# Pieces of 128 rows between large units, gates at steps 31 to 33, and receptance inputs mixed ahead of their projection

## The chip, the core and the metric

The kernel runs on one core of a Trainium2 chip. The metric is the device time of one execution in microseconds (us), the median of three runs. Five engines work side by side and meet at semaphores: TensorE (PE), VectorE (DVE), ScalarE (ACT), GpSimd (POOL), and SyncE (SP), which only issues DMAs.

## The reference, cut to what matters

`x` is 16 sequences of 512 tokens with 128 channels. Two branches read the normalized `xn`; their product is added to `x`.

```python
xn = layernorm(x)
# branch 1: linear recurrence of 16 heads of 8 channels
xx = shift_by_one_token(xn) - xn
r = (xn + xx * maa_r) @ Wr.T + br          # receptance
k = (xn + xx * maa_k) @ Wk.T + bk
v = (xn + xx * maa_v) @ Wv.T + bv
s = wkv(r, k, v, decay, faaaa) @ Wo.T + bo
# branch 2: mixture of experts, 8 experts of width 512, two per token
probs = softmax(xn @ gate_W.T); top2 = top_k(probs, 2)
routed = sum over the two e of probs[e] * ((silu(xn @ w1_e[e]) * (xn @ w3_e[e])) @ w2_e[e])
shared = ((silu(xn @ w1_s) * (xn @ w3_s)) @ w2_s) / 8      # all tokens
out = x + s * silu(0.5 * shared + 0.5 * routed)
```

## The kernel before

All matrix work runs on pairs of half-precision numbers: a value is a high half plus a low remainder, and a product is three matmuls (high with high, high with low, low with high).

**Stages.** First the rows are normalized, transposed and split into `xh` and `xl`. Then one long pipeline of *steps* does the experts; beside it run the routing, the splitting of the experts' weights and, later, the projections of r and k. Last comes the recurrence with the output.

**Units and steps.** `order` is a list of units: 16 shared ones (512 tokens each), 25 wide ones (512 sorted rows of one expert) and 21 narrow ones (256 sorted rows). Eight shared units come first, then two narrow, then the wide ones with a shared one here and there, then the other 19 narrow ones. A shared or wide unit has four steps, one for each 128 of the expert's 512 hidden channels; a narrow unit has two steps, each with 256 rows and two groups of 128 channels. That makes 206 steps. The sorted rows lie in blocks of 256: POOL gathers a block with two indirect DMAs (`pool_sorted`), SP transposes it (`sp_turn`, asked for at the first step of the unit before it), and POOL scatters the results with two more (`pool_scatter`).

**One step i on each engine**, in the order of its queue:
- PE: `pe_up(i)`, lines 1586 to 1588, both up projections into two PSUM banks; it waits for the product of step i-2. Then `pe_down(i - 3)`, lines 1613 to 1615, twelve matmuls of 128 columns. Then a piece of a projection, if one is due (`pe_part`, line 1634).
- ACT: `act_up(i)` (L819, silu of a bank), the copy-out of a unit that has ended (`act_down`), `act_part(i - 1)` (L855), then `act_split(i)` (L823, a half-precision copy of the product).
- DVE: `dve_up(i)` (L1256, the product with the other bank), then what is due of weight splits, gates (`dve_gates`, L1240 to L1248) and masks (L1278 and others), then `dve_split(i)` (L1260, the remainder after the copy of L823), then `dve_part(i - 2)` (L1270).

Steps 0 to 23 are computed in full precision, without L823 and L1260.

**Pieces.** r and k are each projected in 16 pieces of 512 columns. Since a mixed input is a sum of two terms, the present and the previous token, a piece is six matmuls with two premixed weight matrices. `part_at` puts piece n at step 75 + 4n, the r pieces first. ACT adds the bias, DVE makes a decayed copy, and SP stores both (`sp_part(n)`, three steps behind, in SP's one queue with `sp_turn`).

**Expert of a unit.** PE loads the address of a unit's expert into a register (`pe_expert`), and each `weights` call of a routed unit adds an offset to it by a register operation of PE's sequencer.

Of the kernel before, what the change touches and what calls it, by code (L numbers as in the profile page):

```python
# [12 lines left out]
P = 128  # L13
# [23 lines left out]
def constants(routed):  # L37
# [16 lines left out]
        "units": np.repeat(UNIT * np.arange(routed)[None, :], P, 0),  # L54
        "ones": np.ones((P, 1)),
        "eps": np.full((P, 1), 1e-5),
        "count": np.repeat(np.arange(max(P, 2 * routed))[None, :], P, 0),
        "token": (p[:, None] + 1 + P * np.arange(16)[None, :])[:, None, :] * np.array([1, -1])[None, :, None],
        "pad": p[:, None] + 1 + UNIT * (routed - EXPERTS + 1),
# [10 lines left out]
def build(nc, nb, x, decay, per_head, maa, wT, bias, bias_rows, gateT, w1e, w3e, w2e, w1s, w3s, w2s, const, out):  # L70
# [3 lines left out]
    ROUTED = 2 * NTOK // UNIT + EXPERTS - 1  # L74
    WIDES = (2 * NTOK - EXPERTS * (WIDE - 1) + WIDE - 1) // WIDE
    NARROWS = ROUTED - 2 * WIDES
# [4 lines left out]
    FULLS, RESTS = NTOK // WIDE, (2 * NTOK - WIDE * WIDES) // UNIT  # L81
# [7 lines left out]
    with ctx:  # L89
# [82 lines left out]
        w2full = sb("w2full", [P, WIDTH])  # L172
# [43 lines left out]
        eun = late([P, WIDES + NARROWS, EXPERTS - 1])  # L216
        eidf = sb("eidf", [P, WIDES + NARROWS])
        eid = sb("eid", [P, WIDES + NARROWS], I32)

# [10 lines left out]
        ws32r = early([P, 2, P])  # L230
# [18 lines left out]


# [52 lines left out]
        EARLY_NARROWS = 2  # L303
        sorted_units = [("narrow", i) for i in range(EARLY_NARROWS)] + [("wide", i) for i in range(WIDES)]
        sorted_units += [("narrow", i) for i in range(EARLY_NARROWS, NARROWS)]
        order = [("shared", i) for i in range(FIRST)]
        blocks_of, block_at, blocks_done = {}, [], 0
        for kind, i in sorted_units:
            v = len(order)
            blocks = [2 * i, 2 * i + 1] if kind == "wide" else [2 * WIDES + i]  # L310
            blocks_of[v] = range(len(block_at), len(block_at) + len(blocks))
            block_at += blocks
            order.append((kind, i))
            for m in range(MIXED):
                if len(block_at) - len(blocks) < (m + 1) * ROUTED // (MIXED + 1) <= len(block_at):
                    order.append(("shared", FIRST + m))
        unit_of = {q: v for v in blocks_of for q in blocks_of[v]}
        LAG = 3
        steps = [(v, j) for v in range(NU) for j in range(2 if order[v][0] == "narrow" else 4)]
# [110 lines left out]

        LATE_STEP = 72
        R_PARTS, PARTS = NA, 2 * NA
        PART_STEP = 75

        def part_at(i):
            n, r = divmod(i - PART_STEP, 4)
            return n if r == 0 and 0 <= n < PARTS else None
# [218 lines left out]
        def pool_program(e):  # L656
# [16 lines left out]

            def pool_sorted(q):
# [20 lines left out]
            def pool_state0():  # L695
                G.wait_ge(sem["w_hi"], 3 * (EXPERTS + 1))
                G.wait_ge(sem["w_lo"], 3 * (EXPERTS + 1))
                G.memset(st[0], 0.0).then_inc(sem["ready"], 1)
# [52 lines left out]
            for b in range(nb):  # L751
                pool_norm(b)
            for q in range(ROUTED + SCATTER_LAG):
# [24 lines left out]
        def act_program(e):  # L778
# [24 lines left out]
            def act_split_w(k, part):  # L803
# [3 lines left out]
                if (e, part) == (FREE_EXPERTS, 0):  # L807
                    A.wait_ge(sem["decays"], 4)
                    A.wait_ge(sem["mixes"], 6)
# [37 lines left out]
            def act_part(n):  # L847
# [7 lines left out]
                A.activation(rbuf[:, n % 2, :], psum[7], ACT.Identity, bias=brs[:, col:col + 1]).then_inc(sem["part_out"], 1)  # L855

# [128 lines left out]
        def dve_program(e):  # L985
# [22 lines left out]
            def dve_r_weights(step):  # L1008

                if step == 0:  # L1010
# [4 lines left out]
                    V.tensor_scalar(ws32r[:, 0, :], w32r[:, :], omx[:, 0:1], SW, ALU.mult, ALU.mult).then_inc(sem["mixes"], 1)  # L1015
                    V.tensor_scalar(ws32r[:, 1, :], w32r[:, :], mx[:, 0:1], SW, ALU.mult, ALU.mult).then_inc(sem["mixes"], 1)
                if step == 1:
                    V.wait_ge(sem["mixes"], 4)
                    V.tensor_copy(wph[:, 0:4:3, :], ws32r[:, :, :]).then_inc(sem["mixes"], 1)
                    V.wait_ge(sem["mixes"], 5)  # L1020
                    V.tensor_tensor(wpl[:, 0:4:3, :], ws32r[:, :, :], wph[:, 0:4:3, :], ALU.subtract).then_inc(sem["mixes"], 1)
# [72 lines left out]
            def dve_fulls():  # L1094
# [7 lines left out]
                                rep_mid(C("units")[:, 2:2 * FULLS + 2:2], EXPERTS), ALU.is_ge).then_inc(sem["route"], 1)  # L1102
# [25 lines left out]
            def dve_starts():  # L1128

                V.wait_ge(sem["route"], ROUTE_CHOSEN + 10)  # L1130
                V.tensor_scalar(start[:, :], narrow_to[:, 0:EXPERTS], float(UNIT), float(WIDE * WIDES), ALU.mult, ALU.add).then_inc(sem["route"], 1)
# [94 lines left out]
            def dve_unit_experts():  # L1226

                for to, some in ((wide_to, slice(0, WIDES)), (narrow_to, slice(WIDES, WIDES + NARROWS))):
# [8 lines left out]
            def dve_gates():  # L1237

                V.wait_ge(sem["exps"], 1)
                V.tensor_reduce(zsum[:, :], exps[:, :, :], AX, ALU.add).then_inc(sem["gate_step"], 1)  # L1240
                V.tensor_tensor(marked[:, :, :], exps[:, :, :], oh[1][:, :, :], ALU.mult).then_inc(sem["gate_step"], 1)
                V.wait_ge(sem["gate_step"], 2)
                V.tensor_reduce(top[1][:, :], marked[:, :, :], AX, ALU.add).then_inc(sem["gate_step"], 1)
                V.reciprocal(zsum[:, :], zsum[:, :]).then_inc(sem["gate_step"], 1)
                V.wait_ge(sem["gate_step"], 4)
                V.tensor_scalar(zsum[:, :], zsum[:, :], 0.5 / SW / SW, None, ALU.mult).then_inc(sem["gates"], 1)
                V.wait_ge(sem["gates"], 1)
                V.tensor_tensor(pick[:, :], top[1][:, :], zsum[:, :], ALU.mult).then_inc(sem["gates"], 1)  # L1248
# [13 lines left out]
            def dve_part(n):  # L1262
                w = wb if n < R_PARTS else wk
                V.wait_ge(sem["part_out"], n + 1)
                if n == 0:
                    V.wait_ge(sem["hot_used"], NHOTS)
                    V.wait_ge(sem["mixes"], 7)
                if n >= 2:
# [3 lines left out]
                                rep_mid(w[:, :], WIDE // Q), ALU.mult).then_inc(sem["part_decayed"], 1)  # L1272

# [135 lines left out]
            for i in range(NS):  # L1409
# [16 lines left out]
                if i == EXACT:  # L1426
                    dve_gates()
# [61 lines left out]
        def pe_program(e):  # L1489
# [51 lines left out]
            def weights(v, part, c):  # L1541
# [4 lines left out]
                d = bass.ds(expert_at[v] + at, P)  # L1546
                return wh[:, d], wl[:, d]

            def pe_expert(v):
                kind, i = order[v]  # L1550
                if v == FIRST:
                    T.wait_ge(sem["unit_experts"], 1)
                col = i if kind == "wide" else WIDES + i
                expert_at[v] = T.value_load(eid[0:1, col:col + 1], min_val=0, max_val=(EXPERTS - 1) * EW)

            def columns(i):
# [4 lines left out]
                return [(2 * j + c, c * UNIT, UNIT) for c in range(2)]  # L1561

            def pe_up(i):
# [4 lines left out]
                if routed(v):  # L1568
# [7 lines left out]
                    mh, ml = [sx[:, q:q + len(blocks), :, h, :].rearrange("p q t d -> p (q t) d") for h in range(2)]  # L1576
                else:
# [4 lines left out]
                for part in range(2):  # L1582
                    for c, at, n in columns(i):
                        a, b = weights(v, part, c)
# [6 lines left out]
            def pe_down(i, load):  # L1591
# [235 lines left out]
```

## Time and profile before

| | us |
|---|---|
| median of three runs (696.44 to 696.83) | 696.73 |
| the profiled execution | 694.17 |
| its span in the trace | 692.3 |
| product of step 29 to product of the last step, 205 | 390.9 |

In the profile a row is a group of instructions of one line of the kernel, an engine and a tile. Busy shares are means over stages with different limits, so a row is read in its stage. A time in square brackets in a timeline is how long the engine sat idle ahead of the instruction, and whom it waited for. Matmul ends are modelled; distances between matmul starts are measured.

### The profile page before, as it was taken

The page shows a single profiled execution, that of the slowest core. Times are in us where ns is not written, and L with a number is a line of the kernel's source. Part 1 is how long each engine was busy: PE and PEld are TensorE (multiplying, and loading weights), DVE is VectorE, ACT ScalarE, POOL GpSimd, SP SyncE. Part 2 cuts the span into 40 slices and gives each one's busy share as a digit, 9 for nine tenths or more (in the row PEclk, how much of TensorE's full clock was granted, in tenths as well). Part 3 has the DMA queues.
Part 4 walks back from the last instruction along what each step waited for, and adds up shares of the span by engine and source line. Part 5 has one row for each costly group of instructions (what it writes and reads, how often), then busy time and mean ns, then how long its engine had stood idle before and what let it go on. Part 6 is the DMA issues. An engine that isn't in the chain of part 4 may idle for free.

```text
span 692.3 us, 21757 instructions
## 1 busy us (share of the span) xinstructions
PE 641.6 (93%) x8298; PEld 442.5 (64%) x8298; DVE 519.4 (75%) x977; ACT 462.4 (67%) x904; POOL 435.5 (63%) x493
## 2 busy tenths in 40 slices
PE   1879997899999999999999999999996999999992
PEld 1546674666666656666566667887884777777671
DVE  6889999666668786666666665666664999999996
ACT  3974895566666666666666665566665888898872
POOL 4900004457777777776767767676555688888873
PEclk9999999999999999999999999999999999999997
DMA  9976944423323455545443455454735477778752
GB/s 238 209 184 153 205 116 128 79 54 81 81 75 88 116 132 154 155 134 117 128 138 118 129 156 127 115 142 121 120 110 175 150 222 225 229 225 240 220 157 62
DMA packets 145174, 100.49 MB, mean 145 GB/s; under 512 B 67442, under 2 KB 121844, under 8 KB 145076
## 3 DMA queue, kind: packets, MB, share of 16 engines
q1 hardware_dynamic: 135988, 80.47, 44.1%
q0 software_dynamic: 9088, 18.63, 10.6%
q8 instruction: 71, 1.16, 0.7%
q14 instruction: 27, 0.22, 0.1%
HBM read 51.08 MB, written 34.47 MB: 124 GB/s over the span
## 4 chain that ended last, share of the span: by engine, by line
PE 73%; DVE 12%; ACT 4%; DMA 3%; POOL 3%; issue 3%; SPq 1%; POOLq 0%; DVEq 0%; ACTq 0%
PE banks L1586 11%; PE banks L1588 11%; PE banks L1587 11%; PE banks L1634 6%; PE banks L1613 5%; PE banks L1615 5%; PE banks L1614 5%; PE banks L1730 3%; PE banks L1710 3%; PE banks L1659 3%; DVE hidden L1256 2%; POOL hidden L718 2%; PE banks L1538 2%; DVE ffn L1029 1%; PE banks L1674 1%
## 5 line engine op out<-in xcount | busy, mean ns | idle before, releaser
L682 POOL DMA_INDIRECT srows<-normed_rows,source x142 | 143.0, 1007 | 131.0 <-DVE source L1213 73.8
L1260 DVE TENSOR_TENSOR hidden<-hidden 128x512 f16<-128x512 f32 x182 | 125.9, 692 | 117.3 <-ACT hidden L823 116.4
L823 ACT CAST hidden<-hidden 128x512 f16<-128x512 f32 x182 | 112.5, 618 | 127.3 <-DVE hidden L1256 126.4
L1256 DVE TENSOR_TENSOR hidden<-hidden,banks 128x512 f32<-128x512 f32 x206 | 140.1, 680 | 19.4 <-ACT hidden L819 18.7
L819 ACT ACTIVATE hidden<-banks 128x512 f32<-128x512 f32 x206 | 122.2, 594 | 38.1 <-PE banks L1588 37.9
L1613 PE MATMUL banks<-wwords,hidden 128*128 (+1 forms) x728 | 131.8, 219 | 1.5 <-DVE hidden L1260 1.4
L1614 PE MATMUL banks<-wwords,hidden 128*128 (+1 forms) x728 | 131.7, 219 | 0.0
L1615 PE MATMUL banks<-wwords,hidden 128*128 (+1 forms) x728 | 131.6, 219 | 0.0
L1586 PE MATMUL banks<-sx,wwords 128*128 128x512 f16 (+1 forms) x368 | 121.6, 330 | 1.7 <-DMA sx<-srows 1.7
L1588 PE MATMUL banks<-sx,wwords 128*128 128x512 f16 (+1 forms) x368 | 121.6, 330 | 0.0
L1587 PE MATMUL banks<-sx,wwords 128*128 128x512 f16 (+1 forms) x368 | 121.6, 330 | 0.0
L692 POOL DMA_INDIRECT expert_rows<-ybuf,dest x72 | 75.4, 1048 | 42.6 <-issue 19.2
L692 POOL DMA_INDIRECT expert_rows<-rows,dest x70 | 72.6, 1037 | 26.8 <-issue 18.9
L1613 PEld LDWEIGHTS banks<-wwords,hidden 128*128 128x128 f16 x728 | 71.3, 98 | 18.8 <-issue 2.0
L1614 PEld LDWEIGHTS banks<-wwords,hidden 128*128 128x128 f16 x728 | 71.3, 98 | 16.9 <-issue 0.3
L1341 DVE TENSOR_TENSOR wwords<-banks,wmat 128x1024 f32<-128x1024 f32 x64 | 75.2, 1217 | 9.0 <-PE banks L1710 8.7
L1615 PEld LDWEIGHTS banks<-wwords,hidden 128*128 128x128 f16 x728 | 71.4, 98 | 0.0
L1359 DVE SCALAR_TENSOR_TENSOR hidden<-banks,cst,hidden 128x256 f32<-128x256 f32 x128 | 61.4, 481 | 4.1 <-ACT hidden L887 1.2
L1586 PE MATMUL banks<-xh,wwords 128*128 128x512 f16 x128 | 49.8, 389 | 9.0 <-DVE hidden L1256 8.8
L1588 PEld LDWEIGHTS banks<-sx,wwords 128*128 x368 | 36.0, 98 | 25.5
L1587 PE MATMUL banks<-xl,wwords 128*128 128x512 f16 x128 | 49.5, 387 | 0.0
L1588 PE MATMUL banks<-xh,wwords 128*128 128x512 f16 x128 | 49.4, 386 | 0.0
(216 smaller groups left out, 1311.6 us busy)
## 6 DMA issues: line engine op xcount, KB each, us to landing
rows<-x SPq DMA_DIRECT2D x32, 256.0 KB, 5.0
rows<-expert_rows SPq DMA_DIRECT2D x32, 256.0 KB, 3.6
r_rows<-rows SPq DMA_DIRECT2D x16, 256.0 KB, 2.5
rd_rows<-rows SPq DMA_DIRECT2D x16, 256.0 KB, 2.4
stage<-r_rows SPq DMA_DIRECT2D x16, 256.0 KB, 3.7
k_rows<-rows SPq DMA_DIRECT2D x16, 256.0 KB, 2.4
kd_rows<-rows SPq DMA_DIRECT2D x16, 256.0 KB, 2.4
rows<-k_rows SPq DMA_DIRECT2D x16, 256.0 KB, 3.4
```

The costliest lines, as they stand in the source:

```text
L682: G.indirect_dma_start(srows[:, q % NXB, t, :, :].rearrange("p h d -> p (h d)"), None, rows_in, bass.IndirectOffsetOnAxis(source[:, at:at ...
L692: G.indirect_dma_start(rows_out, bass.IndirectOffsetOnAxis(dest[:, at:at + 1], 0), ring_of(q)[:, t, :], None).then_inc(sem[f"y_stored{q % ...
L819: A.activation(sg[:, i % 2, :], psum[2 * (i % 2)][:, :], ACT.Silu, scale=1.0 / SW).then_inc(sem["silu"], 1)
L823: A.copy(guh[:, i % 4, :], gu[:, i % 2, :]).then_inc(sem["gu_hi"], 1)
L1256: V.tensor_tensor(exact_gu[i % 4] if exact(i) else gu[:, i % 2, :], sg[:, i % 2, :], psum[2 * (i % 2) + 1][:, :], ALU.mult).then_inc(sem[" ...
L1260: V.tensor_tensor(gul[:, i % 4, :], gu[:, i % 2, :], guh[:, i % 4, :], ALU.subtract).then_inc(sem["gu_lo"], 1)
L1586: T.matmul(o, a, mh, start=True, stop=False)
L1587: T.matmul(o, a, ml, start=False, stop=False)
L1588: k = T.matmul(o, b, mh, start=False, stop=True)
L1613: T.matmul(o, guh[:, i % 4, s], a, start=(j == 0 and n == 0), stop=False)
L1614: T.matmul(o, guh[:, i % 4, s], b, start=False, stop=False)
L1615: k = T.matmul(o, gul[:, i % 4, s], a, start=False, stop=last)
```

## The change

**Rows in pieces of 128.** What is left of an expert behind its wide units is cut into pieces of 128 rows rather than 256: 35 pieces (`HALVES`) in 18 narrow units of two, 68 blocks in all. A step of a narrow unit now takes one piece through all four groups of 128 channels: 24 up matmuls of 128 columns and 12 down matmuls. Each piece has an expert of its own, whose address is loaded during an earlier step of a wide or shared unit (`loads_at`). There are 199 steps.

**Order.** Behind the first eight shared units come nine groups: a narrow unit, a shared one (none in the first group), a narrow one, three wide ones (four in the eighth group, none in the last).

**Gates.** POOL copies the exponentials to another tile, and `dve_gates` is cut into three parts at steps 31, 32 and 33; it was whole at step 24.

**Receptance.** The input of an r piece is mixed first: DVE adds `xh` and `xl` (`dve_xsum`), ACT scales the previous token (`act_previous`), DVE adds the scaled present one (`dve_mix`), ACT copies to half precision (`act_mix_high`), and DVE takes the remainder (`dve_mix_low`). PE then needs three matmuls for the piece. The r pieces stand at steps 40 + 6n, the k pieces, unchanged, at 134 + 4n.

The diff, cut to its core (the sorting's constants, buffer names and index changes are left out):

```diff
+    HALVES = (2 * NTOK - WIDE * WIDES + EXPERTS * (P - 1)) // P
+    NARROWS = (HALVES + 1) // 2
+    ROUTED = 2 * WIDES + NARROWS
...
+        for m in range(TRIOS):
+            between = range(m * MIXED // TRIOS, (m + 1) * MIXED // TRIOS)
+            order += [("narrow", 2 * m)] + [("shared", FIRST + i) for i in between] + [("narrow", 2 * m + 1)]
+            order += [("wide", i) for i in range(m * WIDES // (TRIOS - 1), min((m + 1) * WIDES // (TRIOS - 1), WIDES))]
...
+        steps = [(v, j) for v in range(NU)
+                 for j in range(min(2, HALVES - 2 * order[v][1]) if order[v][0] == "narrow" else 4)]
...
+        R_STEP, R_EVERY = 40, 6
+        K_STEP, K_EVERY = 134, 4
...
@@ ACT, step i
                     if part_at(i - 1) is not None:
                         act_part(part_at(i - 1))
+                    if mixed_at(i + 2) is not None:
+                        act_mix_high(mixed_at(i + 2))
                     if not exact(i):
                         act_split(i)
+                    if mixed_at(i + 4) is not None:
+                        act_previous(mixed_at(i + 4))
...
@@ DVE, step i
                 if i == EXACT:
-                    dve_gates()
+                    V.wait_ge(sem["exps"], 2)
+                if GATE_STEP <= i < GATE_STEP + 3:
+                    dve_gates(i - GATE_STEP)
...
                 if not exact(i):
                     dve_split(i)
+                if mixed_at(i + 5) is not None:
+                    dve_xsum(mixed_at(i + 5))
+                if mixed_at(i + 3) is not None:
+                    dve_mix(mixed_at(i + 3))
+                if mixed_at(i + 1) is not None:
+                    dve_mix_low(mixed_at(i + 1))
                 if part_at(i - 2) is not None:
                     dve_part(part_at(i - 2))
...
+            def dve_xsum(u):
...
+                V.tensor_tensor(xsum[:, :, :], h, l, ALU.add).then_inc(sem["xsum"], 1)
+            def dve_mix(n):
+                V.wait_ge(sem["mix_prev"], n + 1)
+                V.scalar_tensor_tensor(m, xsum[:, :, 1:P + 1], omx[:, 0:1], m, ALU.mult, ALU.add).then_inc(sem["mixed"], 1)
+            def dve_mix_low(n):
+                V.wait_ge(sem["mix_hi"], n + 1)
+                if n >= 1:
+                    V.wait_ge(sem["part"], n)
+                V.tensor_tensor(mix_lo[:, :], mixed[:, :], mix_hi[:, :], ALU.subtract).then_inc(sem["mix_lo"], 1)
...
@@ PE
             def columns(i):
                 v, j = steps[i]
                 if wide(v):
                     return [(j, 0, WIDE)]
-                return [(2 * j + c, c * UNIT, UNIT) for c in range(2)]
+                return [(c, c * P, P) for c in range(FC)]
...
             def pe_part(n):
+                if n < R_PARTS:
+                    T.wait_ge(sem["mix_lo"], n + 1)
+                    T.matmul(psum[7], wph[:, 0, :], mix_hi[:, :], start=True, stop=False)
+                    T.matmul(psum[7], wph[:, 0, :], mix_lo[:, :], start=False, stop=False)
+                    T.matmul(psum[7], wpl[:, 0, :], mix_hi[:, :], start=False, stop=True).then_inc(sem["part"], 1)
+                    return
```

## Rows read from the trace of the kernel before

**Rows 1.** The page: busy us, share of the span, instructions of each engine.
```profile
PE 641.6 (93%) x8298; PEld 442.5 (64%) x8298; DVE 519.4 (75%) x977; ACT 462.4 (67%) x904; POOL 435.5 (63%) x493
```

**Rows 2.** Busy time by stretch: length, PE, PEld, DVE, ACT, POOL, clock, DMA share, GB/s.
```profile
42.00:129.00 87.00, 76.78 (x542) 52.32 (x540) 81.03 (x166) 58.02 (x99) 11.48 (x11) 0.98 0.68 154
129.00:212.00 83.00, 82.83 (x781) 54.95 (x779) 54.35 (x86) 52.13 (x96) 57.15 (x57) 1.00 0.29 71
212.00:520.00 308.00, 306.02 (x2840) 209.11 (x2838) 202.95 (x321) 194.14 (x342) 217.82 (x213) 1.00 0.49 128
```

**Rows 3.** Timeline of DVE, 283 to 293 us: start, length, line, operation, idle ahead.
```profile
283.78 0.68 DVE L1256 TENSOR_TENSOR hidden<-hidden,banks 128x512 f32<-128x512 f32 x1
...
286.43 0.69 DVE L1256 TENSOR_TENSOR hidden<-hidden,banks 128x512 f32<-128x512 f32 x1 [0.59 <-ACT hidden L819]
287.80 0.69 DVE L1260 TENSOR_TENSOR hidden<-hidden 128x512 f16<-128x512 f32 x1 [0.68 <-ACT hidden L823]
288.40 0.68 DVE L1256 TENSOR_TENSOR hidden<-hidden,banks 128x512 f32<-128x512 f32 x1
289.77 0.69 DVE L1260 TENSOR_TENSOR hidden<-hidden 128x512 f16<-128x512 f32 x1 [0.69 <-ACT hidden L823]
290.38 0.68 DVE L1270 TENSOR_TENSOR rows<-rows,wb 128x512 f32<-128x512 f32 x1
290.98 0.68 DVE L1256 TENSOR_TENSOR hidden<-hidden,banks 128x512 f32<-128x512 f32 x1
...
292.95 0.68 DVE L1256 TENSOR_TENSOR hidden<-hidden,banks 128x512 f32<-128x512 f32 x1
```

**Rows 4.** Timeline of ACT in the same stretch.
```profile
285.80 0.60 ACT L819 ACTIVATE hidden<-banks 128x512 f32<-128x512 f32 x1 [0.69 <-PE banks L1588]
286.29 0.68 ACT L855 ACTIVATE rows<-banks,brs 128x512 f32<-128x512 f32 x1
```

**Rows 5.** Timeline of PE there: first up, first down, next step's first up matmul.
```profile
284.30 0.38 PE L1586 MATMUL banks<-sx,wwords 128*128 128x512 f16 x1
...
285.60 0.22 PE L1613 MATMUL banks<-wwords,hidden 128*128 x1
...
286.27 0.38 PE L1586 MATMUL banks<-sx,wwords 128*128 128x512 f16 x1
```

**Rows 6.** Timeline of DVE at step 24: first and last of the six gate operations.
```profile
111.60 0.68 DVE L1240 TENSOR_REDUCE zsum<-hidden 128x64 f32<-128x512 f32 x1
...
114.32 0.23 DVE L1248 TENSOR_TENSOR pick<-top,zsum 128x64 f32<-128x64 f32 x1
```

**Rows 7.** Timeline of PE: its longest wait within the steps.
```profile
117.00 0.61 PE L1586 MATMUL banks<-xh,wwords 128*128 128x512 f16 x1 [3.79 <-DVE hidden L1256]
```

**Rows 8.** Timeline of DVE at step 72, with a mask ahead of the split.
```profile
213.60 0.68 DVE L1256 TENSOR_TENSOR hidden<-hidden,banks 128x512 f32<-128x512 f32 x1
214.20 1.22 DVE L1278 TENSOR_TENSOR wmat<-wmat,cst 128x1024 f32<-128x1024 f32 x1
...
215.94 0.68 DVE L1256 TENSOR_TENSOR hidden<-hidden,banks 128x512 f32<-128x512 f32 x1
```

**Rows 9.** Line 1586, 135.4 to 136.3 us (narrow step): ns min/median/max, first and last start.
```profile
L1586 PEldq FUSED_REGOPS  x4: 42/46/46, 135.5 to 136.2; - x4
...
L1586 PE MATMUL banks<-sx,wwords x3: 272/272/273, 135.6 to 136.3; 128*128 128x256 f16 x3
```

**Rows 10.** Timeline of DVE: products of step 29 and of the last step, 205.
```profile
128.75 0.68 DVE L1256 TENSOR_TENSOR hidden<-hidden,banks 128x512 f32<-128x512 f32 x1
...
519.69 0.68 DVE L1256 TENSOR_TENSOR hidden<-hidden,banks 128x512 f32<-128x512 f32 x1
```

**Rows 11.** Waits of PE: total us, times, longest.
```profile
PE banks L1586 <- DMA sx<-srows: 1.7, 1, 1.7
```

**Rows 12.** Groups by line and shape: busy us, mean ns, idle before.
```profile
L895 ACT ACTIVATE wwords<-stage,cst 128x512 f32<-128x512 f32 x64 | 42.3, 713 | 0.0
...
L1052 DVE SCALAR_TENSOR_TENSOR wwords<-stage,wwords 128x512 f16<-128x512 f32 x27 | 18.1, 684 | 5.5 <-ACT wwords L811 5.5
```

More of the change, by code:

```diff
@@ L34, with constants @@
 CONST = {}
-def constants(routed):
+def constants(ntok):
     p = np.arange(P)
@@ L248, in build @@
         minus_one = f2
+        take = carve(stage[:, :, :].rearrange("p a b -> p (a b)"))
+        mixed = take([P, 512])
+        mix_hi, mix_lo = [take([P, 512], F16) for i in range(2)]
         take = carve(rows[:, :, :].rearrange("p a b -> p (a b)"))
@@ L697, in pool_state0 @@
                 G.wait_ge(sem["w_lo"], 3 * (EXPERTS + 1))
+                G.wait_ge(sem["part"], R_PARTS)
                 G.memset(st[0], 0.0).then_inc(sem["ready"], 1)
@@ L1545, in weights, with pe_expert @@
                     return wh[:, at:at + P], wl[:, at:at + P]
-                d = bass.ds(expert_at[v] + at, P)
+                d = bass.ds(expert_at[half_of(i)] + at, P)
                 return wh[:, d], wl[:, d]
-            def pe_expert(v):
-                kind, i = order[v]
-                if v == FIRST:
+            needs = [i for i in range(NS) if routed(steps[i][0]) and (i == 0 or half_of(i) != half_of(i - 1))]
+            loads_at = {}
+            for i in reversed(needs):
+                free = [k for k in range(FIRST_STEPS - 4, i) if wide(steps[k][0]) and len(loads_at.get(k, [])) < 1 + (k < FIRST_STEPS)]
+                loads_at.setdefault(free[-1], []).insert(0, i)
+            def pe_expert(i):
+                v, j = half_of(i)
+                if not expert_at:
                     T.wait_ge(sem["unit_experts"], 1)
-                col = i if kind == "wide" else WIDES + i
-                expert_at[v] = T.value_load(eid[0:1, col:col + 1], min_val=0, max_val=(EXPERTS - 1) * EW)
+                col = index(v) if wide(v) else WIDES + 2 * index(v) + j
+                expert_at[v, j] = T.value_load(eid[0:1, col:col + 1], min_val=0, max_val=(EXPERTS - 1) * EW)
             def columns(i):
@@ L1576, in pe_up @@
                     mh, ml = [sx[:, q:q + len(blocks), :, h, :].rearrange("p q t d -> p (q t) d") for h in range(2)]
+                    if not wide(v):
+                        mh, ml = [sx[:, q, j, h, :] for h in range(2)]
                 else:
@@ L1589, in pe_up, with pe_down @@
                 k.then_inc(sem["up"], 1)
-            def pe_down(i, load):
+            def pe_down(i, loads):
                 v, j = steps[i]
@@ L1600, in pe_down @@
                     T.wait_ge(sem["y_out"], v - 1)
-                parts = [(c, at, t) for c, at, n in columns(i) for t in range(n // P)]
+                parts = [(c, at, t if wide(v) else j) for c, at, n in columns(i) for t in range(n // P)]
                 for n, (c, at, t) in enumerate(parts):
-                    if t == 0:
-                        a, b = weights(v, 2, c)
-                    if n == len(parts) // 2 and load is not None:
-                        pe_expert(load)
+                    if n == 0 or not wide(v):
+                        a, b = weights(i, 2, c)
+                    if n == len(parts) // 2:
+                        for step in loads:
+                            pe_expert(step)
                     o = psum[4 + v % 2][:, t * P:(t + 1) * P]
-                    s = slice(at + t * P, at + (t + 1) * P)
+                    s = slice(t * P, (t + 1) * P) if wide(v) else slice(at, at + P)
                     last = last_step_of(i) and n == len(parts) - 1
@@ L1773, in pe_program @@
                 if i >= LAG and i != EXACT + 2:
-                    load = steps[i][0] + 1 if i < NS and last_step_of(i) and routed(steps[i][0] + 1) else None
-                    pe_down(i - LAG, load)
+                    pe_down(i - LAG, loads_at.get(i, []))
                 for n in hots(i - HOT_FIRST - HOT_LAG):
```

145 lines of the change are left out of this document (90 added, 55 removed).

## The prediction

> **What bounds the kernel now.** I read the busy shares first [rows 1]: TensorE (PE) 93%, VectorE (DVE) 75%, ScalarE (ACT) 67%. They invite the reading that only PE matters. The busy time by stretch [rows 2] shows where that share comes from: from 42 to 129 us DVE is busier than PE (81.0 of 87.0 us); from 129 to 520 us PE has no idle to speak of, at a granted clock of 1.00. The stretch to 520 us is a pipeline of 206 steps, and the change rewrites it, so I read one of its cycles engine by engine.
>
> PE [rows 5]: the up phase of a step is six matmuls of 512 columns, 284.30 to 285.60, 1.30 us; the down phase is twelve of 128 columns, 285.60 to 286.27, 0.67 us, or 55.6 ns each. A step costs PE 1.965 us.
>
> DVE [rows 3]: L1256 (the product, "up"), then a wait of 0.68 us for ACT's half-precision copy L823, then L1260 (the remainder, "split"), then at once the next L1256. Two products stand 1.97 us apart (286.43, 288.40). This is a closed ring of DVE, ACT, DVE, since split i waits for ACT's copy of product i, and product i+1 is queued behind split i on DVE. **The ring takes 1.974 us and PE 1.965: they are level.** What stands behind the split lengthens the ring: with `dve_part` there (L1270, 290.38) the products are 2.58 us apart (288.40, 290.98), 0.605 us more, although DVE idles 0.68 us in each step. What stands ahead of the split is hidden as far as that wait goes: a mask of 1.22 us (L1278) makes a step 2.34 us instead of 1.97, so it costs 0.36 [rows 8].
>
> Where pieces are projected the ring has room. Four steps with one piece take 9.17 us (283.78 to 292.95) [rows 3]: PE's 4 x 1.965 plus 1.31 for the piece's six matmuls, 0.22 each. There ACT waits for PE (L819 at 285.80, 0.69 us) [rows 4]. The ring needs only 4 x 1.974 + 0.605 = 8.50. So PE bounds the steps from 75 on, and PE and ring together the steps before.
>
> **The change part by part.** The profiled run took 694.17 us (span 692.3), the median of three runs is 696.73. I sum against the profile and add the difference to the median.
>
> *Fewer rows.* 42 half-steps of 256 rows become 35 steps of 128 rows; 206 steps become 199. All step kinds cost the ring 1.974, so seven steps save 13.8 us. PE's narrow step has 24 up matmuls of 128 columns instead of 12 of 256: 24 x 55.6 = 1.33 us, 2.00 with the down phase, 0.04 more than before. Fewer blocks (68 for 71) spare POOL twelve indirect DMAs, which PE hardly waits for.
>
> *Receptance pieces.* Sixteen pieces lose three matmuls each, 16 x 0.65 = 10.5 us of PE. In exchange each brings three DVE operations (`dve_xsum`, `dve_mix`, `dve_mix_low`) and two ACT operations (`act_previous`, `act_mix_high`). All three on DVE stand behind the split, as `dve_part` does. No row shows the new operations. The nearest, three-operand L1052 and the multiply L895, take 0.68 and 0.71 us [rows 12]. I take 0.605 of ring time each, that of `dve_part`; the lower bound is half of it for the sum of two half-precision rows, the upper 0.7. The Trainium skill, "VectorE: DVE Perf Modes", Mode 2x_1P, lets two 16-bit elements go per cycle only if they are adjacent and 4-byte aligned; this operand begins at an odd column, so by the page it is not halved (no run here shows it).
>
> One period of six steps: xsum, mix and low each lengthen one step by 0.605; `act_previous` stands between a copy and the next silu, and delays that step by about 0.6, but `dve_part` of the piece before falls into the same gap, so the two cost 0.605 together. `act_mix_high` goes ahead of the copy, in ACT's wait. Then a new wait: PE's piece needs `dve_mix_low` of the step before, which DVE reaches late, and the next up phase is queued behind that piece. From the start of low: 0.71 to its end, 0.65 for the piece, 1.30 for the up phase, 0.20 to the silu (285.60 to 285.80), 0.63 to the product (285.80 to 286.43) [rows 3 to 5], 3.49 in all; DVE itself would be there in 0.605 + 1.974 = 2.58. The product is 0.9 late. Period: 6 x 1.974 + 4 x 0.605 + 0.9 = **15.2 us**, where PE needs 12.4 and so idles. The matmuls removed buy nothing there.
>
> *Gates.* Six operations leave DVE at step 24 (111.60 to 114.55) [rows 6], 2.9 us during which PE waits (its 3.79 us end at 117.00 with the product of step 25) [rows 7]. Late next is the weight splitting, whose loads are issued when DVE frees the stage and so move along: I take 2.8, bounds 1.5 to 2.9. At steps 31 to 33 they stand ahead of the split; two pairs of about 1.2 us cost 0.36 to 0.6 each, as the mask does, together 1.0; the last pair is hidden.
>
> *The wait for x rows.* SP issues the transposes of the next unit and, in the same queue, waits for `dve_part` to store a piece. A wide unit behind a two-step narrow one gets its two transposes late. Such a wait appears once now, 1.7 us [rows 11]. In the new order it can fall on steps 136, 156, 176; I take 1.2 each, bounds 0 and 3.
>
> *PE's register operations.* A routed step computes a weight address twice per three matmuls. In a narrow step four of them (L1586) start between 135.5 and 136.2, so one group takes about 0.25 us to issue while its three matmuls take 0.33 [rows 9]. With 128 columns the three take 0.167, so issuing (8 x 0.25 = 2.0 us) outlasts the up phase (1.33). The queue ahead and the ring cover most of it: I take 1.5 us in all; the lower bound is 0, the upper 0.65 for each of the 13 narrow steps behind step 131, 8.5. The Trainium skill, "TensorE: Matmul & The Clock Gate", Back-to-back issue gap, gives about 81 ns per matmul for weight-load and matmul pairs of 128 columns. By that the up phase would be 1.94 us, much as by the issue time; the trace has 55.6 ns.
>
> *Sum.* Now, from the product of step 29 to the last: 128.75 to 519.69, **390.9 us** [rows 10]. After: steps 29 to 35, 6 x 1.974 + 1.0 = 12.8. Steps 35 to 131, 16 x 15.2 = 243.2, plus 1.8 for the masks and bias operations, hitherto partly hidden: 245.0. The other 67 steps, bound by PE: 67 x 1.965 + 16 x 1.31 + 13 x 0.04 = 153.1, plus 3.6 and 1.5: 158.2. Together 416.0, 25.1 more; less 2.8 at step 24: 22.3 more. 694.2 + 22.3 = 716.5 in the profile, **719 us** as a median. What follows the steps is unchanged, as are, within 0.5 us, the prologue and the one-hot columns (136 for 142).
>
> **The rivals.** *PE stays the bound* and DVE does the new work in its waits. Then matmuls count: 42 x 1.965 - 35 x 2.00 = 12.5, 10.5 for pieces, 1.8 for gates net, so 24.8 less: 672 us. Place: the 0.68 us wait ahead of L1260. It decides only if the new operations fit ahead of the split; in their queue order they can't, and L1270 costs 0.605 today [rows 3]. Chance 0.06.
> *Cheaper additions*: PE's wait for low is absorbed, or the sum runs at half: period 14.0 to 14.3, so 14 to 19 us less, about 703. Against it: DVE is the late one in every link of that chain. 0.16.
> *Issue bound*: register operations cost their upper bound and the first four narrow steps 0.65 each: 8.5 + 2.6 - 1.5, about 729. For it: the even spacing in [rows 9]; against it: PE's queue runs ahead. 0.12.
> *Late rows*: the transposes cost 3 us at five places: 719 + 11, 730. 0.10.
> *No change*, new and saved cancel: no mechanism gives it; 0.02.
>
> **How the numbers follow.** The forecast of 719 has 0.54, with a range of its own from 711 to 727. To hold 8 in 10 the range reaches 703 below and 732 above, leaving out the faster case and the ends of the others. A difference of 0.2% is about what a measurement here can tell from none. Faster by more: 0.06; within: 0.02; slower: 0.92.
>
> **What would show it.** Right: products about 2.5 us apart on average in steps 35 to 131, one or two of each six at 1.97; DVE's L1256 waiting for ACT little, PE idle some 2.8 us per six steps with L1256 or the low part as releaser; steps behind 134 in the old cycle of 9.17 us per four; the 3.79 us wait at step 24 gone. Wrong: PE without idle there, or a shorter period, means that the additions are hidden and the first rival holds; narrow steps far above 2.6 us with PE waiting for nothing mean the issue bound.

## The result, and the profile after

| | before | after |
|---|---|---|
| median of 10 runs, us | 695.72 (692.12 to 697.87) | 723.40 (719.6 to 726.5) |
| ratio to before | | 1.040, 95% interval 1.037 to 1.043 |
| profiled execution, its span, us | 694.17, 692.3 | 722.85, 721.0 |

The kernel became 4.0% slower; 719 was forecast. In the spans the loss is 28.7 us, against 22.3 forecast. It is read from the starts of the products (L1298 now, L1256 in [rows 10]):

| stretch, by products | forecast | after | miss |
|---|---|---|---|
| start to step 29 (before: 128.75) | 125.95 | 124.77 | -1.2 |
| 29 to 35 | 12.8 | 12.48 | -0.3 |
| 35 to 131 (receptance pieces) | 245.0 | 250.64 | +5.6 |
| 131 to the last, 198 | 158.2 | 159.85 | +1.65 |
| behind the last (before: 172.61) | 172.61 | 173.26 | +0.65 |

The page of the kernel after: busy time by engine, and the chain of work that ended last, by engine.

```profile
PE 637.5 (88%) x8502; PEld 437.7 (61%) x8502; DVE 540.4 (75%) x1010; ACT 472.5 (66%) x919; POOL 423.9 (59%) x482
...
PE 43%; DVE 24%; ACT 14%; issue 10%; DMA 4%; POOL 3%; SPq 1%; DVEq 0%; POOLq 0%; ACTq 0%
```

DVE's busy time grew by 21.0 us [rows 1], yet its share of the span is the same 75%: reading shares, nothing happened to DVE. PE, with 4 us less to do, fell from 93% to 88%. The stretches say where (columns as in [rows 2]):

```profile
124.77:137.25 12.48, 12.41 (x174) 10.59 (x173) 10.23 (x21) 7.66 (x14) 6.05 (x7) 1.00 0.23 59
137.25:387.89 250.64, 214.51 (x2105) 142.88 (x2104) 172.63 (x276) 151.00 (x269) 157.83 (x154) 0.99 0.36 96
387.89:547.74 159.85, 156.62 (x1549) 104.82 (x1546) 98.40 (x152) 98.09 (x171) 102.84 (x101) 0.99 0.45 125
```

In the 250.64 us of the receptance pieces **no engine is full**: PE 86%, DVE 69%, ACT 60%. What bounds there is a chain that goes from engine to engine. One period of six steps on DVE (timeline, to be set beside [rows 3]):

```profile
185.79 0.68 DVE L1298 TENSOR_TENSOR hidden<-hidden,banks 128x512 f32<-128x512 f32 x1
...
187.76 0.68 DVE L1312 TENSOR_TENSOR rows<-rows,wb 128x512 f32<-128x512 f32 x1
188.37 0.68 DVE L1298 TENSOR_TENSOR hidden<-hidden,banks 128x512 f32<-128x512 f32 x1
...
190.34 0.74 DVE L1334 SCALAR_TENSOR_TENSOR stage<-w_xsum,omx,stage 128x512 f32<-128x512 f32 x1
191.00 0.68 DVE L1298 TENSOR_TENSOR hidden<-hidden,banks 128x512 f32<-128x512 f32 x1
...
192.98 0.68 DVE L1298 TENSOR_TENSOR hidden<-hidden,banks 128x512 f32<-128x512 f32 x1
...
194.95 0.68 DVE L1340 TENSOR_TENSOR stage<-stage 128x512 f16<-128x512 f32 x1
195.55 0.68 DVE L1298 TENSOR_TENSOR hidden<-hidden,banks 128x512 f32<-128x512 f32 x1
...
198.55 0.69 DVE L1298 TENSOR_TENSOR hidden<-hidden,banks 128x512 f32<-128x512 f32 x1 [0.94 <-ACT hidden L841]
...
200.53 0.69 DVE L1327 TENSOR_TENSOR w_xsum<-xh,xl 128x516 f32<-128x516 f16 x1
201.14 0.68 DVE L1298 TENSOR_TENSOR hidden<-hidden,banks 128x512 f32<-128x512 f32 x1
```

Read the distances of the products (L1298): 2.58 with `dve_part` (L1312), 2.63 with `dve_mix` (L1334), 1.98 with nothing, 2.57 with `dve_mix_low` (L1340), 3.00, and 2.59 with `dve_xsum` (L1327). Together **15.35 us, where 15.2 were forecast**. The step of 3.00 us is the new wait. PE stands 1.82 us at the piece, behind the low part, and the next up phase is queued behind that piece:

```profile
195.78 0.38 PE L1719 MATMUL banks<-stage,wph 128*128 128x512 f16 x1 [1.82 <-DVE stage L1340]
```

Low starts at 194.95 and the late product at 198.55, 3.60 us later (3.49 forecast). Without that wait the product would have come at 197.52 (split at 196.91 plus 0.605), so the wait costs 1.03, not 0.9.

The rest of the miss in this stretch is one place, step 76. SP's queue (SPq), and PE around it:

```profile
229.80 0.32 SPq L545 DMA_DIRECT2D r_rows<-rows  x1
234.86 0.32 SPq L547 DMA_DIRECT2D rd_rows<-rows  x1
235.28 2.25 SPq L559 DMA_DIRECT2D stage<-r_rows  x3
237.63 5.13 SPq L537 DMA_TRANSPOSE sx<-srows  x4
```

```profile
242.08 0.39 PE L1675 MATMUL banks<-sx,wwords 128*128 128x512 f16 x1 [3.68 <-DMA sx<-srows]
...
242.91 0.63 PE L1675 MATMUL banks<-sx,wwords 128*128 128x512 f16 x1
243.33 0.63 PE L1676 MATMUL banks<-sx,wwords 128*128 128x512 f16 x1
...
246.36 0.38 PE L1675 MATMUL banks<-sx,wwords 128*128 128x512 f16 x1
246.58 0.38 PE L1676 MATMUL banks<-sx,wwords 128*128 128x512 f16 x1
```

SP stood from 229.80 to 234.86 until the decayed copy of piece 5 could be stored, then issued three loads for the recurrence, and only then the transposes of the next wide unit. PE waited 3.68 us for them. And then, from 242.91 to 245.89, its matmuls of 512 columns stood 0.42 us apart, where 0.22 is the rule.

Step 156, in the next stretch, shows the same, there with three loads of k between the store and the transposes:

```profile
440.33 1.74 SPq L574 DMA_DIRECT2D rows<-k_rows  x3
442.16 5.12 SPq L537 DMA_TRANSPOSE sx<-srows  x4
```

```profile
446.84 0.39 PE L1675 MATMUL banks<-sx,wwords 128*128 128x512 f16 x1 [2.33 <-DMA sx<-srows]
```

### The profile page after: what moved, and what is told of

Its sections match the earlier page's. It is cut to its first block, busy times and chain, and to the rows that moved or that the text cites. A ratio compares the mean times of both kernels' runs of the same rounds, so it can differ in the third digit from the quotient of the medians.

```text
span 721.0 us, 22637 instructions
## 1 busy us (share of the span) xinstructions
PE 637.5 (88%) x8502; PEld 437.7 (61%) x8502; DVE 540.4 (75%) x1010; ACT 472.5 (66%) x919; POOL 423.9 (59%) x482
## 4 chain that ended last, share of the span: by engine, by line
PE 43%; DVE 24%; ACT 14%; issue 10%; DMA 4%; POOL 3%; SPq 1%; DVEq 0%; POOLq 0%; ACTq 0%
DVE hidden L1298 8%; ACT hidden L845 7%; PE banks L1675 5%; PE banks L1677 5%; PE banks L1676 5%; PE banks L1755 3%; PE banks L1806 3%; PE banks L1826 3%; PE banks L1730 3%; ACT hidden L841 2%; PE banks L1704 2%; PE banks L1703 2%; POOL hidden L739 2%; PE banks L1705 2%; DVE rows L1312 2%
## 5 line engine op out<-in xcount | busy, mean ns | idle before, releaser
L702 POOL DMA_INDIRECT srows<-normed_rows,source x136 | 138.0, 1014 | 147.8 <-DVE source L1253 61.5
L1302 DVE TENSOR_TENSOR hidden<-hidden 128x512 f16<-128x512 f32 x175 | 121.1, 692 | 109.0 <-ACT hidden L845 108.7
L845 ACT CAST hidden<-hidden 128x512 f16<-128x512 f32 x175 | 108.0, 617 | 117.7 <-DVE hidden L1298 115.3
L1298 DVE TENSOR_TENSOR hidden<-hidden,banks 128x512 f32<-128x512 f32 x199 | 135.4, 680 | 35.8 <-ACT hidden L841 35.8
L1675 PE MATMUL banks<-sx,wwords 128*128 128x128 f16 (+1 forms) x480 | 129.3, 289 | 13.7 <-DMA sx<-srows 6.9
L1703 PE MATMUL banks<-wwords,hidden 128*128 (+1 forms) x700 | 128.4, 220 | 1.3 <-DVE hidden L1302 1.2
L1677 PE MATMUL banks<-sx,wwords 128*128 128x128 f16 (+1 forms) x480 | 129.4, 289 | 0.0
L1676 PE MATMUL banks<-sx,wwords 128*128 128x128 f16 (+1 forms) x480 | 128.4, 287 | 0.0
L1704 PE MATMUL banks<-wwords,hidden 128*128 (+1 forms) x700 | 127.7, 220 | 0.0
L1705 PE MATMUL banks<-wwords,hidden 128*128 (+1 forms) x700 | 127.6, 220 | 0.0
L712 POOL DMA_INDIRECT expert_rows<-ybuf,dest x68 | 70.1, 1032 | 33.7 <-issue 19.2
L1703 PEld LDWEIGHTS banks<-wwords,hidden 128*128 128x128 f16 x700 | 68.9, 98 | 18.9 <-issue 2.1
L1704 PEld LDWEIGHTS banks<-wwords,hidden 128*128 128x128 f16 x700 | 68.8, 98 | 17.2 <-issue 0.6
L1705 PEld LDWEIGHTS banks<-wwords,hidden 128*128 128x128 f16 x700 | 68.9, 98 | 0.0
L1675 PEld LDWEIGHTS banks<-sx,wwords 128*128 x480 | 46.7, 97 | 35.2 <-issue 17.9
L1677 PEld LDWEIGHTS banks<-sx,wwords 128*128 x480 | 46.9, 98 | 25.2 <-issue 0.8
L1676 PEld LDWEIGHTS banks<-sx,wwords 128*128 x480 | 47.2, 98 | 15.2 <-issue 0.5
L1675 PE MATMUL banks<-xh,wwords 128*128 128x512 f16 x128 | 49.6, 387 | 6.2 <-DVE hidden L1298 5.7
```

Source lines behind the costliest of these rows:

```text
L712: G.indirect_dma_start(rows_out, bass.IndirectOffsetOnAxis(dest[:, at:at + 1], 0), ring_of(q)[:, t, :], None).then_inc(sem[f"y_stored{q % ...
L845: A.copy(guh[:, i % 4, :], gu[:, i % 2, :]).then_inc(sem["gu_hi"], 1)
L1298: V.tensor_tensor(exact_gu[i % 4] if exact(i) else gu[:, i % 2, :], sg[:, i % 2, :], psum[2 * (i % 2) + 1][:, :], ALU.mult).then_inc(sem[" ...
L1302: V.tensor_tensor(gul[:, i % 4, :], gu[:, i % 2, :], guh[:, i % 4, :], ALU.subtract).then_inc(sem["gu_lo"], 1)
L1675: T.matmul(o, a, mh, start=True, stop=False)
L1676: T.matmul(o, a, ml, start=False, stop=False)
```

## The experiments

Each kernel is the changed one with the edit shown; the times are medians of four runs (one for the eighth), the ratios are to the kernel before, run on the same chip. The changed kernel's 723.40 us was not measured again beside them: the kernel before took 694.6 to 695.9 us in these sessions and 695.72 in that of the result, so a difference to 723.40 is uncertain by up to 1.1 us from this alone.

**1. Three operations ahead of the split.**

```diff
@@ DVE, step i
-                if not exact(i):
-                    dve_split(i)
                 if mixed_at(i + 5) is not None:
                     dve_xsum(mixed_at(i + 5))
...
                     dve_mix_low(mixed_at(i + 1))
+                if not exact(i):
+                    dve_split(i)
```

> The three new VectorE operations of a receptance piece (xsum, mix, low) stand ahead of the split of their step instead of behind it; nothing else differs from the changed kernel. Ring theory (an operation behind the split lengthens the closed round of VectorE and ScalarE by its whole length, one ahead of it lies in the 0.68 us wait for ScalarE's copy): a period of six steps falls from 15.35 us to 12.5 to 12.9, so 16 periods lose 39 to 45 us, 679 to 684 us. Rival A (VectorE's added work costs its length wherever it stands): 723, no change. Rival B (the wait for low is the main cost, the rest is hidden already): 16 x 1.03 = 16 us less, 707.

Measured: 684.68 us, ratio 0.984 (0.980 to 0.988). The same work in another order takes 38.7 us less than the changed kernel and is faster than the kernel before. A step of its DVE timeline:

```profile
270.45 0.68 DVE L1298 TENSOR_TENSOR hidden<-hidden,banks 128x512 f32<-128x512 f32 x1
271.05 0.68 DVE L1340 TENSOR_TENSOR stage<-stage 128x512 f16<-128x512 f32 x1
271.82 0.69 DVE L1302 TENSOR_TENSOR hidden<-hidden 128x512 f16<-128x512 f32 x1
272.43 0.68 DVE L1298 TENSOR_TENSOR hidden<-hidden,banks 128x512 f32<-128x512 f32 x1
```

The low part fills the time in which DVE waited for ACT's copy, and the products stand 1.98 us apart, as in a step without it. An undisturbed period takes 12.73 us (products of steps 59 and 65: 190.81 and 203.54). Both rivals fall. The gain is just short of the expected 39 to 45; PE's waits for x rows are longer here, 8.6 us in all against 6.9.

**2. The low part one step earlier.**

```diff
-                if mixed_at(i + 1) is not None:
-                    dve_mix_low(mixed_at(i + 1))
+                if mixed_at(i + 2) is not None:
+                    dve_mix_low(mixed_at(i + 2))
```

> Only the low part is made one step earlier, behind the split of the step before; order and operations are else those of the changed kernel. If TensorE's wait for low delays one product per period by about 1.03 us (the 3.00 us step against 1.97), as forecast with 0.9, that step falls to 1.97 and the time by 16 x 1.03 = 16 us, to 707 us. Rival (that wait only stands in place of a wait for the ring, as TensorE is not the bound here): 723, no change.

Measured: 708.39 us, ratio 1.018 (1.014 to 1.023), 15.0 less than the changed kernel. A period is now 14.31 us, 1.04 less (products of steps 60 and 66):

```profile
197.06 0.68 DVE L1298 TENSOR_TENSOR hidden<-hidden,banks 128x512 f32<-128x512 f32 x1
...
211.37 0.68 DVE L1298 TENSOR_TENSOR hidden<-hidden,banks 128x512 f32<-128x512 f32 x1
```

So the wait for low has a price of its own, 16 x 1.04 = 16.6 us, beside the four lengthened steps.

**3. The receptance part undone.** The pieces are six matmuls with two weight matrices again; nothing is mixed.

```diff
-        R_STEP, R_EVERY = 40, 6
-        K_STEP, K_EVERY = 134, 4
+        R_STEP, R_EVERY = 71, 4
+        K_STEP, K_EVERY = 135, 4
...
-                if n < R_PARTS:
-                    T.wait_ge(sem["mix_lo"], n + 1)
...
-                    return
```

> The pieces of 128 rows, their order and the moved gates stay; the receptance pieces are six matmuls with two weight matrices again, every four steps from step 71 on (k pieces from 135 on). If the forecast's terms hold, what is left is seven steps fewer, the gates' gain and the late rows: 12.5 for steps 29 to 35, 71 for steps 35 to 71 at 1.974, 127 x 1.965 + 32 x 1.31 + 1.3 = 293 for the rest, and some 6 for late rows and masks, against 423 now: 683 us, 678 to 689. Rival (the narrow steps with their 24 short matmuls and their register operations are the costly part): no faster than the kernel before, 696 or more.

Measured: 678.45 us, ratio 0.977 (0.972 to 0.981). Rows of 128, their order and the gates gain 2.3% by themselves; the mixing, as it was placed, costs 45 us. The time is below the expected 683, which had some 6 us for late rows and masks; late rows didn't come: here the store of a piece falls behind the transposes in SP's queue, and the list of PE's waits has none for x rows.

**4. The transposes asked for earlier.**

```diff
 def turned_at(i):
-            return blocks_of.get(v + 1, []) if j == 0 else []
+            if j > 0:
+                return []
+            later = [u for u in (v + 1, v + 2) if u in blocks_of]
+            return [q for u in later for q in blocks_of[u]
+                    if v == (u - 2 if wide(u) and not wide(u - 1) else u - 1)]
```

> The changed kernel, but the transposes of a wide unit behind a two-step narrow one are asked for one unit earlier in SyncE's queue, ahead of the stores that they stood behind. If SyncE's order is what makes rows late, the long steps 76, 77, 136, 156, 157 (together some 9 us above their neighbours) become ordinary: 714 us. Rival (the transposes are late since the transfers or the gathers ahead of them are slow): the same waits, 722 to 725.

Measured: 715.12 us, ratio 1.029 (1.025 to 1.033), 8.3 less. SP, and PE at step 76:

```profile
219.54 3.83 SPq L541 DMA_TRANSPOSE sx<-srows  x3
...
234.83 0.32 SPq L551 DMA_DIRECT2D rd_rows<-rows  x1
```

```profile
238.30 0.39 PE L1679 MATMUL banks<-sx,wwords 128*128 128x512 f16 x1
```

The transposes now go ahead of the stores, and step 76 starts with no wait. Against this run's products the late rows of the changed kernel cost 3.1 us between steps 35 and 131 (250.64 against 247.50) and 5.3 behind it (159.85 against 154.55). The place in SP's queue was the cause. The transfers were not slower where loads stood ahead: from the first of these transposes to PE's first matmul passed 4.45 us at step 76 and 4.68 at 156, and 5.08 at 136 without loads (SP at 392.98, PE at 398.06). The loads delay the issue.

**5 and 6. The sum computed twice, in two places.** The second one stands behind the split of the first one's step, or one step later and ahead of the split.

```diff
@@ fifth
+                    dve_xsum(mixed_at(i + 5), True)
@@ sixth
+                if mixed_at(i + 4) is not None:
+                    dve_xsum(mixed_at(i + 4), True)
                 if not exact(i):
                     dve_split(i)
```

> The changed kernel with the sum of the two halves (xsum) computed twice for each of the 16 receptance pieces, the second time right behind the first, behind the split. Ring theory: each further operation behind a split lengthens one step by 0.605 to 0.75 us (it waits for the first one's end), 16 of them 9.7 to 12 us: 733 to 735 us. Rival (VectorE is busy only 69% of that stretch, 172.6 of 250.6 us, so 16 operations of 0.69 find room): 723.

> As before, xsum computed twice, but the second time one step later and ahead of that step's split. Ring theory: the second one lies in the 0.68 us wait for ScalarE's copy and costs 0 to 1.5 us in all: 723 to 725 us. Rival (an added operation costs its length in either place): 733 to 735 us.

Measured: 736.93 us behind the split, ratio 1.060 (1.056 to 1.063), and 723.56 ahead of it, ratio 1.042 (1.039 to 1.044). In the medians the same 16 operations cost 13.5 us in one place and 0.2 in the other. DVE in the fifth and in the sixth kernel (L1329 is the sum):

```profile
203.48 0.69 DVE L1302 TENSOR_TENSOR hidden<-hidden 128x512 f16<-128x512 f32 x1 [0.68 <-ACT hidden L845]
204.09 1.52 DVE L1329 TENSOR_TENSOR w_xsum<-xh,xl 128x516 f32<-128x516 f16 x2
205.52 0.68 DVE L1298 TENSOR_TENSOR hidden<-hidden,banks 128x512 f32<-128x512 f32 x1
```

```profile
201.62 0.68 DVE L1298 TENSOR_TENSOR hidden<-hidden,banks 128x512 f32<-128x512 f32 x1
202.22 0.69 DVE L1329 TENSOR_TENSOR w_xsum<-xh,xl 128x516 f32<-128x516 f16 x1
202.98 0.69 DVE L1302 TENSOR_TENSOR hidden<-hidden 128x512 f16<-128x512 f32 x1
...
204.19 0.68 DVE L1298 TENSOR_TENSOR hidden<-hidden,banks 128x512 f32<-128x512 f32 x1
```

In the sixth the products are 2.57 us apart, as they were at this step without the second sum (2.58, with `dve_part` behind the split). In the fifth the step grew from 2.59 to 3.42, 0.83 and not 0.605, as the second sum waits for the first one's end; this is so in all 16 periods.

The 0.2 is less than the trace shows: from product 35 to 131 the sixth kernel takes 3.0 us more than the changed one (253.64), the fifth 12.7 (263.36). At 12 of the 16 places the second sum cost nothing. Ahead of products 73, 79, 85 and 91 another operation already stood in front of the split (at 73 a mask of 1.22 us), and the distances grew by 0.25 to 0.81, 2.3 us together. That the median hardly moved comes from elsewhere: steps 156, 157 and 159 were 1.15 us shorter, and the part behind the last product took 171.9 us instead of 173.3.

**7. Everything in the gaps.** The edits of 1 and 4, with `dve_part` ahead of the split too, and on ACT:

```diff
+                    if mixed_at(i + 4) is not None:
+                        act_previous(mixed_at(i + 4))
                     if not exact(i):
                         act_split(i)
-                    if mixed_at(i + 4) is not None:
-                        act_previous(mixed_at(i + 4))
```

> The changed kernel with xsum, mix, low and the decayed copy ahead of the split, the scaling of the previous token ahead of ScalarE's copy, and the early request of the transposes; the work is the same. Ring theory: TensorE becomes the bound with 12.4 to 12.6 us per six steps against 12.73 with three operations moved, and the long steps 76, 77, 136, 156, 157, 159 (11.6 us above their neighbours there) are gone: 684.7 - 11.6 - 2 to 3, about 670 us, 667 to 675. Rival (the late rows and TensorE's waits overlap with what was moved, so that the gains don't add): 677 to 685.

Measured: 670.49 us, ratio 0.965 (0.963 to 0.968), the fastest of all, with every operation of the changed kernel. Page and, for the receptance pieces (steps 35 to 131), the stretch:

```profile
PE 623.9 (93%) x8502; PEld 434.4 (65%) x8502; DVE 541.1 (81%) x1010; ACT 474.5 (71%) x919; POOL 429.6 (64%) x482
...
PE 75%; DVE 10%; POOL 4%; ACT 4%; issue 3%; DMA 3%; SPq 1%; POOLq 0%; DVEq 0%; ACTq 0%
```

```profile
138.26:343.30 205.04, 204.76 (x2106) 140.75 (x2105) 173.06 (x276) 150.32 (x269) 155.39 (x147) 1.00 0.44 115
```

DVE and ACT are as busy there as in the changed kernel (173.06 and 150.32 us; 172.63 and 151.00), but in 205.04 us instead of 250.64, and PE is without idle. The chain is PE's again.

**8 and 10. Narrow steps without register operations.** The weights of narrow steps stand at a fixed address, that of expert 0. The kernel leaves out the choice of the expert there, so these rows get a wrong routed result; the matmuls are as many. The tenth kernel has the edit of 4 as well.

```diff
+                if not wide(v):
+                    return wh[:, at:at + P], wl[:, at:at + P]
                 d = bass.ds(expert_at[half_of(i)] + at, P)
```

> The changed kernel, but the narrow steps take the weights of expert 0 at a fixed address, without TensorE's register operations (the routed result of these rows is that of the wrong expert; the matmuls are as many). If these operations cost 1.5 us as taken in the forecast, or the 1.2 us by which steps 135 to 195 with narrow units stand above the ordinary cycle of 9.19 us per four: 721 to 723 us. Rival (issue bound, 8 to 11 us): 712 to 715.

> Narrow steps with weights at a fixed address (expert 0, so those rows' routed result is of the wrong expert), and the transposes asked for early, so that late rows can't cover the difference. If the register operations cost only the 0.2 us of steps 151, 171 and 195, 0.6 us less than with early transposes alone: 714.5 us. If the 727.9 us of the fixed narrow steps came from the fixed addresses and not from late rows (steps 76, 89, 136, 156, 176): 718 us or more. Issue bound: 706 or less.

Measured: 727.9 us in the one run of the eighth, against the expected 721 to 723. Its products show long steps at 76, 77, 136, 156 and, new, 176 (6.94 us at step 156), and at 89 (4.50 instead of 3.29). At 76, 136, 156 and 176 rows come late, by amounts that vary with the timing. So the tenth takes late rows away: 713.02 us, ratio 1.027 (1.023 to 1.030), 2.1 below the fourth. The first matmuls of three groups in narrow step 75, in the changed kernel and in the tenth:

```profile
236.63 0.23 PE L1675 MATMUL banks<-sx,wwords 128*128 128x128 f16 x1
...
236.88 0.23 PE L1675 MATMUL banks<-sx,wwords 128*128 128x128 f16 x1
...
237.13 0.23 PE L1675 MATMUL banks<-sx,wwords 128*128 128x128 f16 x1
```

```profile
235.59 0.22 PE L1681 MATMUL banks<-sx,wwords 128*128 128x128 f16 x1
...
235.75 0.22 PE L1681 MATMUL banks<-sx,wwords 128*128 128x128 f16 x1
...
235.92 0.22 PE L1681 MATMUL banks<-sx,wwords 128*128 128x128 f16 x1
```

Groups of three stand 0.25 us apart with register operations and 0.167 without. But between products 35 and 131 that hides behind the ring: the fourth and the tenth kernel take 247.5 and 248.0 us there. The tenth even loses 0.8 us, at steps 89 and 90, and not by late rows, as the expectation has it for 89: PE is through narrow step 88 sooner and stands 2.43 us for the low part (1.56 in the fourth), and then its granted clock is 0.68 in the mean from 273.90 to 277.40 (1.00 in the fourth kernel, from 273.95 to 277.45). In the eighth it is a wait of 2.42 us and a clock of 0.56. Behind 131 the fixed addresses take 153.9 us against 154.55, mostly at steps 151, 171 and 195 (2.70 instead of 2.85 to 2.97). So the operations cost 0.6 us; the rest of the 2.1 lies behind the last product (172.8 and 171.6) and within the spread of the runs.

**9. The gates at step 24.**

```diff
-                if GATE_STEP <= i < GATE_STEP + 3:
-                    dve_gates(i - GATE_STEP)
+                    for step in range(3):
+                        dve_gates(step)
```

> The changed kernel with the six gate operations at step 24 again, all between its product and its split. If they cost their length of 2.9 us there and 0.66 us at steps 32 and 33, as in the forecast (2.8 and up to 1.0), the products of steps 24 and 29 stand 17.2 us apart instead of 14.4, those of 29 and 35 11.85 instead of 12.48, and the time is 2.2 us longer: 725.6 us. Rival (at step 24 the splitting of the weights is late anyway and covers them): 14.4 to 15.5 between the products of 24 and 29 and 723 us.

Measured: 725.69 us, ratio 1.046 (1.042 to 1.050), 2.3 more than the changed kernel; the intervals of the two ratios overlap, so the trace has to decide. Products of steps 24, 29 and 35:

```profile
110.52 0.68 DVE L1298 TENSOR_TENSOR hidden<-hidden,banks 128x512 f32<-128x512 f32 x1
...
128.52 0.68 DVE L1298 TENSOR_TENSOR hidden<-hidden,banks 128x512 f32<-128x512 f32 x1
...
140.75 0.69 DVE L1298 TENSOR_TENSOR hidden<-hidden,banks 128x512 f32<-128x512 f32 x1
```

18.00 us from 24 to 29 against 14.41 in the changed kernel, 12.23 from 29 to 35 against 12.48: the move gains 3.6 and gives back 0.25. The weight splits don't cover the gates at step 24.

## Why the prediction was right, and where it was off

- **The bound.** That the ring of DVE, ACT and DVE sets the pace, and that an operation's place against the split decides its price, is shown by 1, 5, 6 and 7. The matmuls saved bought nothing: in the changed kernel PE idles 36 us in that stretch. Behind the split an operation costs the time from its start to the next start (0.605 to 0.83 us here); ahead of it it costs nothing only while the wait has room.
- **The period.** Four lengthened steps and one late product came as listed, `dve_part` and ACT's scaling in one gap. Too small by 0.15: mix takes 0.66 of the ring (190.34 to 191.00), not 0.605, and low's wait is 1.03, not 0.9. That is 2.4 us of the 5.6 missed there.
- **The sum of half-precision rows** takes 0.691 us on average for 516 columns, so it isn't halved. The forecast leaned on the odd first column. The Trainium skill, "VectorE: DVE Perf Modes", What auto-detection actually checks, asks for 16-bit elements in every tensor of the operation, and this result is 32-bit: by that rule the column has no part in it. No run here had an even column or a 16-bit result.
- **Late rows: the step that failed.** The forecast put 1.2 us each at steps 136, 156 and 176. They cost 8.4 us in all (experiment 4): 3.19 at 76 and 77, 1.06 at 136, 4.16 from 156 to 159 and nothing at 176. At 136, where only a store stands ahead of the transposes, the size was about right. The forecast left out step 76, and it left out that at 76 and 156 three loads of the recurrence stand in SP's queue as well, which put the transposes off by 2.35 and 1.83 us, and that PE's clock is lower behind those two waits (last section). This is 4.8 of the 6.4 us by which the sum was short; the 0.65 behind the last product are within what the runs here differ by (170.7 to 175.8). Seen afterwards, rows can be late in this order where the store of a piece comes one SP step ahead of the request, at 76, 136, 156 and 176.
- **Behind step 131** misses offset each other in part, which is luck: late rows 5.3 instead of 3.6, register operations 0.6 instead of 1.5, and the steps without either 153.9 (tenth kernel) instead of 153.1.
- **Gates.** Step 24 itself shrank from 5.27 to 2.40 us (products at 110.36 and 112.76; before 111.00 and 116.27), 2.87 less, where 2.8 was forecast. Up to step 29 the gain is 3.98: 0.64 came ahead of step 24 and 0.47 behind it. The kernels here that share the code up to there have product 24 between 110.36 and 112.25, so this part differs from run to run. At steps 31 to 33 the price was 0.64 (12.48 - 6 x 1.974), not 1.0.
- **Register operations** cost 0.6 us, not 1.5; the issue bound falls. The Trainium skill, "TensorE: Matmul & The Clock Gate", Back-to-back issue gap, has about 81 ns per matmul for weight-load and matmul pairs of 128 columns. The groups above, 0.25 us for three, would fit that, but the same pairs at a fixed address take 0.167 us, 55.6 ns each: in this kernel the distance was that of the register operations, not of the weight loads.
- **The rival "PE stays the bound", 672 us**, got 0.06, as the queue order rules it out. Experiment 7 changes the order in the queues of DVE, ACT and SP and nothing else, and takes 670.5, 24.2 below the kernel before on its chip; the rival's sum has 24.8. Its mechanism is there once its condition is made true. The total agrees better than its parts: between product 29 and the last one 19.4 us were saved (371.5 against 390.9) where its terms give 22.0, and 1.9 lie behind the last product, where it has none.
- **Cheaper additions, about 703**: two of its links, a low part that is not waited for and a sum at half price, didn't hold; experiment 2 shows what the first would have given, 708.

## What to carry to other kernels

Where no engine is full, look for a closed ring of short operations and ask of every added one on which side of the ring's wait it stands: here that was 0.83 us for each of 16 operations on one side, and nothing for 12 of the same 16 on the other; the other four found the wait already filled. Work moved from the busiest engine to one with idle time gains only if it goes into that idle time, and idle time between two links of a ring belongs to what is queued ahead of the second link. In a queue that issues several kinds of DMA, whatever stands ahead of a load with a wait of its own decides when the load starts.

## What was not expected of the hardware

- **Behind a long wait of PE its clock can be lower, so the wait costs more than its length.** Granted clock (the third number from the end) in the 4.3 us behind the waits of 3.68 us (step 76) and 2.33 us (step 156), which were matmuls without a gap:

```profile
242.08:246.40 4.32, 4.32 (x22) 2.47 (x23) 1.64 (x3) 1.29 (x3) 3.41 (x4) 0.60 0.34 80
446.84:451.13 4.29, 4.29 (x22) 2.44 (x23) 0.69 (x1) 1.29 (x3) 3.38 (x4) 0.60 0.52 138
```

  0.60 in the mean, with 0.22 us between matmuls of 512 columns at first and at the end, and 0.42 in between: most of the stretch ran at the lower of the two levels, 1.2 GHz. It is not only so behind waits for rows: in the tenth kernel PE had waited 2.43 us for the low part. Behind the waits of 1.82 us for low the distance stayed 0.22. The step behind the long wait (77) took 3.43 us in this run and 3.00 with early transposes; step 157 took 3.05 and 2.58.
- **Two sums in a row on DVE, the second waiting for the first one's end**, stand 0.83 us apart (experiment 5), where operations without such a wait stand 0.605 apart.
